# Two rankings of one graph layer: one runs five tiles ahead of the other, four comparison buffers, products ahead of one-hots

## The diff under test

- c's tiles are ranked five ahead of r's: in the turn in which c's tile t is done, r's tile t-5 is. When c's last tile is summed, r's tiles 12 to 21 are still to do; before, it was 17 to 21.
- Four buffers of comparisons in place of three. ACT's row sums wrote their unused main output to the fourth; they now write it to other memory (FR, and from r's tile 15 on RF, after a wait for `s_ends`).
- r's tiles 12 and 13 are compared ahead of c's `settle`, tile 14 behind c's permuted values, and tiles 15 to 21 behind the weights w88. On ACT, the row sums of 15 to 21 come behind all six `spread_out`, and ahead of `sums_out(0)`. On PE, the column sums of 14 and 15 come ahead of `block_sums(0)`, of 16 to 18 behind it, and of 19 to 21 behind `both_parts(0)`.
- For both kinds, `valued` and `places` now come ahead of `hots`.

```diff
--- before.py
+++ after.py
@@ -282,8 +282,9 @@
             behind.setdefault(min(2 * g + 4, T), []).append(("products", g))
 
 
-        STEPS = [(kind, t) for t in range(T - 5) for kind in range(2)]
-        STEPS += [(kind, t) for kind in (1, 0) for t in range(T - 5, T)]
+        RL = 5
+        STEPS = [s for t in range(T - 5) for s in ((1, t), (0, t - RL)) if s[1] >= 0]
+        STEPS += [(1, t) for t in range(T - 5, T)] + [(0, t) for t in range(T - 5 - RL, T)]
         STEP = {s: n for n, s in enumerate(STEPS)}
         KEY = [(rcb[:, 0, :], srow), (rcb[:, 1, :], scol)]
 
@@ -314,6 +315,14 @@
         def upper(u, rows, w):
 
             return ring[0:rows, u % 6, 0:w].bitcast(BF16).rearrange("p (n c) -> p n c", c=2)[:, :, 1]
+
+        def dump_late(kind, t):
+
+            return kind == 0 and t >= 15
+
+        def dump_of(kind, t):
+
+            return (RF if dump_late(kind, t) else FR)[:, 0:1408].bitcast(BF16)
 
         def less_no(n):
 
@@ -718,29 +727,32 @@
                 av.wait_ge(s_less, less_no(m + 1))
                 av.wait_ge(s_rkset, 1)
                 av.wait_ge(s_rowsum, m)
-                S.activation(Cb[3][0:rows, 0:(t + 1) * P], Cb[m % 3][0:rows, 0:(t + 1) * P], ACT.Copy,
+                if dump_late(kind, t):
+                    av.wait_ge(s_ends, 3)
+                S.activation(dump_of(kind, t)[0:rows, 0:(t + 1) * P], Cb[m % 4][0:rows, 0:(t + 1) * P], ACT.Copy,
                              accum_out=racc[kind][0:rows, t:t + 1]).then_inc(s_rowsum, 1)
 
             for it in range(T):
                 for part, g in behind.get(it, []):
                     xw_part(part, g)
                 if it >= 6:
-                    for kind in range(2):
-                        row_sum(kind, it - 6)
+                    row_sum(1, it - 6)
+                    if it >= 6 + RL:
+                        row_sum(0, it - 6 - RL)
             xw_part("products", 9)
-            row_sum(0, 16)
+            row_sum(1, 16)
             xw_part("rows", 10)
-            row_sum(1, 16)
+            row_sum(0, 16 - RL)
             xw_part("products", 10)
             for t in range(T - 5, T):
                 row_sum(1, t)
-            for t in (T - 5, T - 4):
+            for t in (12, 13):
                 row_sum(0, t)
             av.wait_ge(s_padr, 1)
             S.activation(l_w, srow, ACT.Exp, scale=SLOPE).then_inc(s_lexp, 1)
             av.wait_ge(s_lexp, 1)
             S.activation(lhl[:, 0, :], l_w, ACT.Copy).then_inc(s_lexp, 1)
-            row_sum(0, T - 3)
+            row_sum(0, 14)
 
             def spread_out(n):
 
@@ -756,8 +768,8 @@
             S.activation(w88[:, :, 0:T], wU, ACT.Copy).then_inc(s_whi, 1)
             for n in range(2, 6):
                 spread_out(n)
-            row_sum(0, T - 2)
-            row_sum(0, T - 1)
+            for t in range(15, T):
+                row_sum(0, t)
             reg = {}
 
             def den_exp(jt, wide):
@@ -1108,14 +1120,14 @@
                     dv.wait_ge(s_rcE, t // 2 + 1)
                     dv.wait_ge(s_key, t // 2 + 1)
                     dv.wait_ge(s_const, CONST)
-                    if n >= 3:
-                        dv.wait_ge(s_rkmm, n - 2)
-                        dv.wait_ge(s_rowsum, n - 2)
+                    if n >= 4:
+                        dv.wait_ge(s_rkmm, n - 3)
+                        dv.wait_ge(s_rowsum, n - 3)
                     else:
                         dv.wait_ge(s_rsum, 1)
                     if t:
-                        V.tensor_scalar(Cb[n % 3][0:rows, 0:lo], key[0:rows, 0:lo], sc1, None, ALU.is_le).then_inc(s_less, 1)
-                    V.scalar_tensor_tensor(Cb[n % 3][0:rows, lo:lo + P], key[0:rows, lo:lo + P], sc1, U[0:rows, :],
+                        V.tensor_scalar(Cb[n % 4][0:rows, 0:lo], key[0:rows, 0:lo], sc1, None, ALU.is_le).then_inc(s_less, 1)
+                    V.scalar_tensor_tensor(Cb[n % 4][0:rows, lo:lo + P], key[0:rows, lo:lo + P], sc1, U[0:rows, :],
                                            ALU.is_le, ALU.mult).then_inc(s_less, 1)
 
             def settle(kind):
@@ -1208,11 +1220,11 @@
                 dv.wait_ge(s_tail, TAIL * it + 2)
                 norm_in(h, it, s_tail, TAIL * it + 2)
                 if it >= 5:
-                    rank_steps([(0, it - 5), (1, it - 5)])
+                    rank_steps([s for s in ((1, it - 5), (0, it - 5 - RL)) if s[1] >= 0])
             rank_steps([(1, t) for t in range(T - 5, T)])
             V.tensor_tensor(srow[:, T - 1:T], srow[:, T - 1:T], no_node, ALU.add).then_inc(s_padr, 1)
             V.memset(both, 0.0).then_inc(s_both, 1)
-            rank_steps([(0, T - 5)])
+            rank_steps([(0, 12)])
             dv.wait_ge(s_padr, 1)
             V.tensor_scalar(r01n, srow, SLOPE, None, ALU.mult).then_inc(s_padr, 1)
             dv.wait_ge(s_both, 1)
@@ -1220,13 +1232,12 @@
                 V.tensor_tensor(both[:, p0:p0 + n * T].rearrange("p (q k) -> p q k", q=n),
                                 ident[:, k0:k0 + T].unsqueeze(1).broadcast_to([P, n, T]),
                                 ident[:, k0 + T:k0 + 2 * T].unsqueeze(1).broadcast_to([P, n, T]), ALU.add).then_inc(s_both, 1)
-            rank_steps([(0, T - 4)])
+            rank_steps([(0, 13)])
             split_ok = thirds(1)
             settle(1)
-            hots(1)
             valued(1, split_ok)
             places(1)
-            rank_steps([(0, T - 3)])
+            hots(1)
             k = own.step(in_order(1, cs))
             dv.wait_ge(s_dve, k)
             V.tensor_scalar(c99, cs, 1.0 - SLOPE, None, ALU.mult).then_inc(s_c99, 1)
@@ -1236,6 +1247,7 @@
             V.tensor_tensor(idx[:, 1, :], x_, y_, ALU.add).then_inc(s_idxc, 1)
             dv.wait_ge(s_lexp, 2)
             V.tensor_tensor(lhl[:, 1, :], l_w, lhl[:, 0, :], ALU.subtract).then_inc(s_padr, 1)
+            rank_steps([(0, 14)])
 
 
             def per_node(row):
@@ -1258,7 +1270,7 @@
                 V.tensor_tensor(w88[:, :, (2 + q) * T:(3 + q) * T], mLU[:, :, 0:T], per_node(lhl[:, q, :]), ALU.mult).then_inc(s_w88, 1)
             dv.wait_ge(s_whi, 1)
             V.tensor_tensor(w88[:, :, T:2 * T], wU, w88[:, :, 0:T], ALU.subtract).then_inc(s_w88, 1)
-            rank_steps([(0, T - 2), (0, T - 1)])
+            rank_steps([(0, t) for t in range(15, T)])
             V.scalar_tensor_tensor(e_bias, above_all, is_u, own_tile, ALU.mult, ALU.add).then_inc(s_ebias, 1)
 
 
@@ -1294,9 +1306,9 @@
 
             split_ok = thirds(0)
             settle(0)
-            hots(0)
             valued(0, split_ok)
             places(0)
+            hots(0)
             dv.wait_ge(s_dve, first_ok)
             oh_ok = own.step(V.tensor_tensor(oh, per_tile(base), per_node(first_col), ALU.is_equal))
             for c in range(3):
@@ -1695,7 +1707,7 @@
                     pe.wait_ge(s_ao, 9)
                     TE.matmul(PSALL[:, 6 - kind, 0:T], U[0:1, :], U[0:1, 0:T], start=True, stop=False)
                 for b in range(t + 1):
-                    ins = TE.matmul(PSALL[:, 6 - kind, b:b + 1], Cb[m % 3][0:rows, b * P:(b + 1) * P],
+                    ins = TE.matmul(PSALL[:, 6 - kind, b:b + 1], Cb[m % 4][0:rows, b * P:(b + 1) * P],
                                     ones[0:rows, :], start=False, stop=(t == T - 1 and b == t))
                 ins.then_inc(s_rkmm, 1)
 
@@ -1741,19 +1753,20 @@
                 for part, g in behind.get(it, []):
                     xw_part(part, g)
                 if it >= 7:
-                    for kind in range(2):
-                        col_sums(kind, it - 7)
+                    col_sums(1, it - 7)
+                    if it >= 7 + RL:
+                        col_sums(0, it - 7 - RL)
             xw_part("products", 9)
-            for kind in range(2):
-                col_sums(kind, 15)
+            col_sums(1, 15)
+            col_sums(0, 15 - RL)
             xw_part("rows", 10)
-            for kind in range(2):
-                col_sums(kind, 16)
+            col_sums(1, 16)
+            col_sums(0, 16 - RL)
             xw_part("products", 10)
             for t in range(T - 5, T):
                 col_sums(1, t)
-            col_sums(0, T - 5)
-            col_sums(0, T - 4)
+            for t in (12, 13):
+                col_sums(0, t)
 
 
             def ordered(kind):
@@ -1806,7 +1819,6 @@
             pe.wait_ge(s_xwc, len(PAIR))
             pe.wait_ge(s_key, len(PAIR))
             ordered(1)
-            col_sums(0, T - 3)
             pe.wait_ge(s_gset, 5)
             pe.wait_ge(s_ncs, 1)
             TE.matmul(PSALL[:, 7, 0:T - 1], lasts[:, 0, :], ncs[:, 0:T - 1], start=True, stop=True).then_inc(s_ends, 1)
@@ -1819,11 +1831,15 @@
                 rows = rows_of(t)
                 m = TE.matmul(PSALL[:, 7, 64:64 + 2 * T], onesb[0:rows, :], mLU[0:rows, t, :], start=(t == 0), stop=(t == T - 1))
             m.then_inc(s_count, 1)
+            for t in (14, 15):
+                col_sums(0, t)
             block_sums(0)
```

(6 more changed lines are left out.)

## The computation

```python
# N = 2708 nodes, 128 features; adj is 0/1
x = layernorm(x + L0(x, adj))            # layer 0: normalised and attention diffusion
# layer 1:
XW = X @ W
s_col = XW @ a[0, :128];  s_row = XW @ a[0, 128:]
Z1  = leaky_relu(s_row[:, None] + s_col[None, :], 0.01)
den = exp(Z1)
num = A @ den
att = where(num != 0, den / num, 0)
H   = A @ (att @ XW)
x = layernorm(x + H)
```

## Baseline

| what | value |
|---|---|
| time before, median of 3 | 649.95 us (647.13 to 650.79) |
| the profiled execution: its time / its span | 648.9 us / 647.1 us |
| busy share of the span: PE, DVE, ACT, POOL | 87%, 77%, 65%, 62% |
| 250 to 275 us: busy PE, DVE, ACT; granted clock | 24.15, 17.53, 16.30 us of 25; 1.00 |
| 275 to 300 us | 23.77, 20.57, 22.17 us; 1.00 |
| 300 to 325 us | 13.35, 20.32, 23.39 us; 0.69 |
| 325 to 350 us | 15.44, 21.59, 15.90 us; 0.63 |
| 350 to 375 us | 22.01, 17.66, 6.73 us; 1.00 |
| chain of waits: L721 (row sums, ACT), whole span | 3% |

### One profiled run, no edit

How to read it: one execution, slowest core, us unless ns; L and a number is a source line. 1 busy time by engine, 2 the same in 40 slices (tenths; PEclk the granted TensorE clock), 3 DMA queues, 4 the chain that set the end, 5 groups by cost and what they waited for, 6 DMA issues and landing times.

```text
span 647.1 us, 11836 instructions
## 1 busy us (share of the span) xinstructions
PE 561.2 (87%) x4145; PEld 346.3 (54%) x4145; DVE 496.8 (77%) x985; ACT 419.7 (65%) x713; POOL 403.8 (62%) x463
## 2 busy tenths in 40 slices
PE   0899999899898979997539898899999999969993
PEld 0555555343344868886538553444444444448882
DVE  3777877987996644788787867899998999985452
ACT  3888777699996614689966237787877888850000
POOL 6798887699998154556104235687777788204663
PEclk9899999999999689999558999999999999978997
DMA  7999985000000000000000121333332233000100
GB/s 128 107 109 108 108 298 189 1 1 1 2 0 7 1 8 24 21 18 10 18 1 26 54 81 48 95 95 90 90 101 64 81 104 95 24 5 18 29 26 17
DMA packets 19929, 37.23 MB, mean 58 GB/s; under 512 B 2586, under 2 KB 11054, under 8 KB 19854
## 3 DMA queue, kind: packets, MB, share of 16 engines
q0 software_dynamic: 7392, 24.32, 20.9%
q1 hardware_dynamic: 12462, 11.98, 5.6%
HBM read 48.72 MB, written 10.45 MB: 91 GB/s over the span
## 4 chain that ended last, share of the span: by engine, by line
PE 54%; DVE 21%; ACT 12%; issue 8%; POOL 1%; DVEq 1%; DMA 1%; SPq 1%; POOLq 0%; ACTq 0%
PE PSALL L1949 9%; PE PSALL L1573 8%; PE PSALL L1628 7%; PE PSALL L1641 6%; PE PSALL L1848 5%; DVE ring L1439 4%; DVE ring L1432 4%; PE PSALL L1777 3%; ACT AW L721 3%; PE PSALL L1908 3%; ACT ring L641 3%; PE PSALL L1618 2%; ACT PSALL L646 2%; PE PSALL L1609 2%; DVE FR L1439 2%
## 5 line engine op out<-in xcount | busy, mean ns | idle before, releaser
L444 POOL TENSOR_TENSOR R<-R,ring 128x452 f32<-128x452 f32 (+2 forms) x126 | 144.9, 1170 | 20.4 <-ACT ring L641 17.1
L1573 PE MATMUL PSALL<-XN 128*128 128x452 f16 (+2 forms) x396 | 97.8, 357 | 5.9 <-DVE ring L1022 5.8
L641 ACT ACTIVATE ring<-ring,sm 128x452 f32<-128x452 f32 (+1 forms) x132 | 86.9, 661 | 20.1 <-DVE ring L1022 19.8
L1848 PE MATMUL PSALL<-AW,R 128*128 128x452 fp8e4 (+1 forms) x348 | 77.5, 354 | 16.6 <-DVE R L1371 10.3
L1022 DVE TENSOR_TENSOR ring<-PSALL,AT 128x452 f32<-128x452 f32 (+1 forms) x132 | 81.0, 618 | 10.8 <-PE PSALL L1573 9.3
L505 POOL DMA_INDIRECT AW<-ATd,FR x44 | 56.1, 1276 | 32.5 <-DVE FR L1322 17.8
L1029 DVE TENSOR_TENSOR AW<-PSALL,ring 128x452 bf16<-128x452 f32 (+2 forms) x106 | 65.3, 617 | 8.4 <-ACT PSALL L646 8.1
L1908 PE MATMUL PSALL<-ring,XW 128*128 128x452 bf16 (+1 forms) x300 | 67.7, 360 | 1.0 <-DVE ring L1439 1.0
L1573 PEld LDWEIGHTS PSALL<-XN 128*128 128x128 f16 (+1 forms) x396 | 36.6, 97 | 53.7 <-DVE ring L1022 14.5
L646 ACT ACTIVATE PSALL<-ring 128x452 f32<-128x452 f32 (+2 forms) x106 | 58.4, 551 | 9.6
L1628 PE MATMUL PSALL<-ring,AO 128*128 128x452 bf16 (+2 forms) x220 | 62.3, 364 | 1.9 <-DVE AW L1029 1.7
(11 more groups left out here) (280 smaller groups left out, 1065.6 us busy)
## 6 DMA issues: line engine op xcount, KB each, us to landing
AT<-in_adjT POOLq DMA_DIRECT2D x22, 338.5 KB, 35.2
ATd<-AT SPq DMA_DIRECT2D x2, 3723.5 KB, 17.4
X<-in_x SPq DMA_DIRECT2D x2, 704.0 KB, 6.1
XWd<-ring SPq DMA_DIRECT2D x11, 128.0 KB, 1.8
out<-ring SPq DMA_DIRECT2D x21, 64.0 KB, 1.5
AW<-ATd,FR POOLq DMA_INDIRECT x44, 4.3
X<-XWd,idx POOLq DMA_INDIRECT x22, 2.5
Wt<-in_W SPq DMA_DIRECT2D x1, 64.0 KB, 3.2
```

The lines of the kernel that those rows point to most:

```text
L444: i = G.tensor_tensor(ES_, ES_, z, ALU.add)
L641: S.activation(z, z, ACT.Exp, scale=bcol[0:rows, :]).then_inc(s_exp, 1)
L1573: m = TE.matmul(PSALL[0:rows, b, 0:w], lh[:, jt * P:jt * P + rows], rh[:, c0:c0 + w], start=(k == 0), stop=(k == 2))
L1848: TE.matmul(PSALL[:, b, 0:w], den_h[:, s + 1 + q, :, part], AW[:, jt % 3, q, c0:c0 + w], start=(q == 0 and part == 1), stop=False)
```

## Expected

ACT's row sums were taken to bound the kernel late in the ranking. From 649.95 us, 7 less ahead of c, 12.5 more for r's late tables and 0.5 for tile 14 gave about 656, set to 655, range 648.5 to 661.

## Measured

The edit cost 1.5% of the run time.

| | before | after |
|---|---|---|
| time, median of 4 and 4 | 650.37 us (647.13 to 651.34) | 659.38 us (658.42 to 659.63) |
| ratio after / before | | 1.0147, 95% interval 1.0116 to 1.0178 |
| profiled execution: time / span | 648.9 / 647.1 us | 659.3 / 657.5 us |

The account below looks back on a forecast made before the run.

Parts of the forecast that it names:

- The main cause: ACT behind the last `spread_out`: seven r row sums take about 16.8 us, r's sorted values come about 12.5 us later.
- the sum: Whole kernel: 649.95 - 7 + 12.5 + 0.5, about 656 us, set to 655 for a possibly larger gain.
- The gain ahead of c: Up to c's sorted values: 7 us less, 5 from lead, buffer and shorter waits, 2 from `hots` behind the products.
- The opposite fear: Ahead of c: full 9.6 us or more come off, plus 2 to 4 from waits, 647 us; no separate chance given.
- Products ahead of one-hots: Between c's `settle` and sorted values: PE multiplies while `hots` runs its 3.67 us, 2 us less.
- The tile 14: r's tile 14, behind c's permuted values: adds about 0.5 us on DVE and ACT.

Follow-up runs that it names:

- before, PE kept busy: Kernel before with 14 extra matmuls on PE, results unused, in its wait ahead of layer 1's first sums: 650.55 us, ratio 1.0020 (0.9996 to 1.0043).

## Review

### Why the prediction was too small

655 us was predicted, 5 more than before, with a range of 648.5 to 661; it took 659.38, 9.0 more than before. The direction and the main cause were right, the size was not.

**The main cause, as predicted.** The kernel ranks the nodes twice, by c and by r, and with c's tiles five ahead, seven of r's row sums (tiles 15 to 21) are left for ACT behind its last copy of spread c. They take 16.7 us there; two took 5.2 us before. r's `settle`, which turns its ranks into a permutation, cannot start until they are done, and r's tables are what layer 1 starts from. Forecast was a `settle` 14 us later against the start of the block sums, and sorted values of r 12.5 us later; the traces have 14.5 and 12.9. Five idle row sums put into the same place of the kernel before, and nothing else, made r's `settle` 11.0 us later and cost 11.4 us (660.29 against 648.86 us, ratio 1.0190, interval 1.0163 to 1.0216). With lead and late ranking undone and the rest of the change kept, the kernel took 649.78 us, ratio 1.0017 (0.9993 to 1.0041) to the kernel before.

**The step that failed: a term missing from the sum, the clock at layer 1's start.** The sum went from r's late tables straight to the end. But PE, which waits for them, came to layer 1 at half the clock: its first eight matmuls took 3.17 us in place of 1.69, the two behind them 0.96 in place of 0.55, and eight more behind a wait of 1.35 us took 3.16 in place of 1.70. From the first sums of layer 1 to its first group of four it was 22.88 us in place of 18.82: 4.1 us that the sum did not have. With 33 and 22 idle matmuls in PE's two waits the stretch took 18.82 us again, and the kernel's ratio to before went from 1.0147 to 1.0100 (intervals 1.0116 to 1.0178 and 1.0068 to 1.0131, which overlap). The profile before hinted at it: clocks of 0.69 and 0.63 in the stretches in which PE had 13 to 15 us of work in 25. The Trainium skill, page "TensorE: Matmul & The Clock Gate", section "What's actually happening", lists the idle array at 1.2 GHz, half of its full clock. The traces agree: eight matmuls of 452 columns took 3.17 us behind 4.78 us of waiting, and 1.69 us behind 0.57.

The prediction fell short by about the same 4 us, but that match is partly luck, since other errors stood beside it with both signs, as follows. The 4.1 us also compare single traces. The kernel before ran its first eight at full clock in its trace, while with lead and late ranking undone they ran at half of it behind the same wait of 2.99 us; so some executions of the kernel before may lose 2.8 us there too. How many do is not known.

**The gain ahead of c was counted too high, by 1.6 us.** Forecast were 7 us up to c's sorted values, 5 from the lead and 2 from the products ahead of the one-hots; 5.4 came. (One more us was taken off the sum for a gain that might be larger still.) Of the 5 us, 3.2 were for r's row sums, shorter by 0.53 us a turn over the six turns that ACT bounds, and 1.8 were a guess for the fourth buffer and shorter waits. c's `settle` came 3.3 us earlier: 0.8 with the fourth buffer alone, 2.5 with the lead. The opposite fear, that all 9.6 us of removed row sums come off ahead of c and the kernel ends at 647 us, fell with it. Between the first row sum and c's `settle` ACT's busy time went from 65.7 to 56.1 us, 9.6 less, but its idle time went from 17.5 to 23.9 us, as its waits for PE grew from 14.7 to 22.6 us.

**Products ahead of one-hots.** 2 us forecast. From c's `settle` to its sorted values 10.55 us became 8.45 in the whole change, but 9.65 with the reordering alone, and the kernel's time with it alone did not move (647.14 against 648.42 us, ratio 0.9992, interval 0.9970 to 1.0013). It could give only what DVE had waited for PE, 0.81 us; the rest came of leaving no comparison of r between the two (before, tile 19's stood there). So the 2 us came, but the reordering to which they were put down gave 0.9 of them.

**The tile 14.** In the kernel after, r's tile 14 is compared right behind c's sorted values, for which 0.5 us were forecast, on DVE and ACT. The stretch from c's sorted values to the first block sum became 1.1 us longer, and on another engine: the chain of waits runs through PE, whose column sums of r's tiles 14 and 15 now stand right ahead of the block sums and take 0.86 us of it (31 matmuls, from 339.34 to 340.20 us).

**The sum, mended**, from the first row sum of each trace: c's sorted values 5.4 us earlier; 1.1 given back; r's sorted values 12.9 us later against the block sums; together 8.6 us, and 4.1 of the clock: 12.6 us. The spans differ by 10.4, since the stretch ahead of the rankings was 2.45 us shorter in the trace after. 1.7 of the 2.45 us were there by 31 us of the span, early in layer 0, in work that is the same in both; the rest was not settled. In the executions that were timed the difference is 9.0 us.

**Why the order behind it matters.** r's `settle` started 4.1 us behind the end of the last row sum, where it was 0.35 us before. ACT's copy of the first block sums, ready since 344.4 us, stood behind the last row sum at 355.93. PE waited 6.5 us for it, then ran `both_parts` in 1.87 us (0.92 before, at full clock) and three column sums before r's `settle` could start at 360.16. With the copy moved ahead of the last four row sums `settle` started 3.2 us earlier and the ratio to before was 1.0102 (1.0067 to 1.0136). The Trainium skill, page "PSUM — Partial Sum Buffer", section "Engine vs sequencer instructions", says that "ScalarE/VectorE/GpSimdE queues are strict FIFO". The trace agrees: that copy ran 11.5 us after its data was there.

### What to carry to other kernels

Work that is deferred on an engine's queue delays everything behind it on that queue, and whoever waits for that: price the deferral at the place where it lands (here 16.7 us where nothing was idle), and count an advance only over the turns in which that engine is the bound (3.3 us of 9.6). Where a change makes PE wait longer ahead of dense work, add the clock as a term: here it was 4.1 us of 12.6. Reordering two producers gains about the wait that the row of the consumer shows, here 0.81 us (0.9 measured).

### What the runs showed of the hardware

Eight matmuls of 452 columns at layer 1's start, by the wait ahead of them, one trace each:

| kernel | wait ahead, us | the eight, us |
|---|---|---|
| before, PE kept busy | 0.31 | 1.69 |
| after, PE kept busy | 0.57 | 1.69 |
| before | 2.99 | 1.69 |
| products ahead of one-hots, alone | 2.99 | 1.69 |
| lead undone | 2.99 | 3.17 |
| after, copy moved | 3.36 | 3.17 |
| before, five idle row sums | 3.44 | 3.17 |
| after | 4.78 | 3.17 |

The same wait of 2.99 us left the clock at 2.4 GHz in two kernels and at 1.2 GHz in a third, and in the kernel after a wait of 1.35 us behind some 12 us of nearly unbroken work at full clock (383.93 to 396.0 us) was followed by eight matmuls at half of it (granted clock 0.51 from 397.37 to 400.6 us). So the length of the wait alone does not tell the clock behind it. Where only the first eight and what follows them were hit, it cost 2.8 us (21.59 us in place of 18.82 with the lead undone). Whether executions of one and the same kernel differ by that was not traced.
